# New slot tables, and SyncE instead of ScalarE issues the transfers of the maxima's rows

### What does this kernel compute?

```python
mod = (silu(c) @ wmod).reshape(16, 6, 1, -1)             # sa, ca, ga, sb, cb, gb
h = layernorm(x) * (1 + ca) + sa
qkv = einsum('bsh,oh->bso', layernorm(h)*ln_gamma + ln_beta, W_qkv) + b_qkv
probs = softmax(q @ k.T / sqrt(8)); ctx = probs @ v      # 16 heads
x = x + ga * (h + ctx @ W_out.T + b_out)
h = layernorm(x) * (1 + cb) + sb
gate_logits = h.mean(axis=1) @ gate_w.T + gate_b         # top 2 of 4 experts per sequence
# expert e (one of the two):
o = softmax(q_e @ k_e.T / sqrt(8)) @ v_e                 # 16 heads, q_e, k_e, v_e from h
y = layernorm(h + o @ ow_e.T + ob_e) * n1w + n1b
y = layernorm(y + relu(y @ l1w.T + l1b) @ l2w.T + l2b) * n2w + n2b
x = x + gb * sum_e gate_weight_e * y_e
```

### What does the change do?

Both tables of slots are new. The two transfers of the maxima's rows are issued by SyncE at the very start of its step, behind a wait for the row that ScalarE writes in the same step; ScalarE no longer issues them. Their wait on the row, their sources, targets and semaphore are the same.

```diff
 SLOTS_A = {
-    "last quad": 1, "v": 2, "context back": 3, "max turn": 5, "context turn": 7, "h turn": 8,
-    "q, k": 11, "out": 12, "x turn": 12,
-    "x norm": 0, "context": 2, "max row": 6, "max lanes": 7, "context out": 9, "h out": 9,
-    "q out": 12, "k out": 13, "x out": 14,
-    "vx": 3, "norm": 3, "h sums": 4, "divide": 5, "h norm": 6, "x sums": 10, "residual": 13,
-    "sums": 14, "sums join": 14, "token sums": 15,
+    "v": 0, "last quad": 1, "context back": 2, "max turn": 5, "context turn": 7, "h turn": 8, "q, k": 11,
+    "out": 13, "x turn": 14,
+    "x norm": 0, "context": 1, "max row": 4, "h out": 7, "context out": 11, "q out": 11,
+    "k out": 12, "x out": 14,
+    "vx": 1, "divide": 3, "h sums": 4, "h norm": 6, "norm": 7, "x sums": 12, "residual": 13, "sums": 15,
+    "sums join": 15, "token sums": 15,
 }
 SLOTS_F = {
-    "last quad": 1, "v": 2, "context back": 3, "x turn": 4, "max turn": 6, "context turn": 6, "hidden 0": 7,
-    "q, k": 8, "hidden 1": 10, "out": 10, "ffn 0": 15, "ffn 1": 15,
-    "context": 2, "x out": 5, "max row": 6, "max lanes": 7, "relu 0": 8, "q out": 9, "k out": 10,
-    "context out": 7, "relu 1": 13,
-    "last residual": 0, "last join": 3, "norm": 2, "vx": 3, "last norm": 6, "divide": 5,
-    "residual": 14, "sums join": 15,
+    "last quad": 1, "v": 2, "context back": 4, "x turn": 4, "max turn": 5, "context turn": 6, "hidden 0": 6,
+    "q, k": 8, "hidden 1": 11, "out": 13, "ffn 0": 15, "ffn 1": 15,
+    "context": 1, "x out": 3, "max row": 5, "context out": 5, "relu 0": 6, "q out": 9,
+    "k out": 11, "relu 1": 13,
+    "last residual": 0, "norm": 2, "vx": 3, "last join": 4, "divide": 4, "last norm": 6, "residual": 13,
+    "sums join": 14,
 }
...
             def body(f):                                   # SyncE
                 u, m = f.u, f.m
                 a, n = u + 3, (m + 3) % 2
+                if f.maxrow:
+                    sp.wait_ge(s_mrow, u + 2)
+                    for o in range(2):
+                        sp.dma_start(qst[(m + 1) % RING][P // 2 * o + SLOTS:P // 2 * o + LANES],
+                                     mrow[2 * PAIRS * o:2 * PAIRS * (o + 1)]).then_inc(s_mld, 16)
                 if f.stack:
                     sp.wait_ge(s_parts, a + 1)
...
                         a.activation(mrow[:], mT, ACT.Copy).then_inc(s_mrow, 1)     # ScalarE
-                    if due(f.maxrow, "max lanes", c):
-                        act.wait_ge(s_mrow, q + 1)
-                        for o in range(2):
-                            act.dma_start(qst[(m + 1) % RING][P // 2 * o + SLOTS:P // 2 * o + LANES],
-                                          mrow[2 * PAIRS * o:2 * PAIRS * (o + 1)]).then_inc(s_mld, 16)
```

### What does the profiler show before the change?

One profiled execution on the slowest core, in us unless ns is written; L12 is line 12 of the kernel. 1 busy time (PEld: TensorE's weight loads), 2 busy tenths in 40 slices (PEclk: granted clock), 3 DMA queues, 4 the chain that ended last, 5 costly groups with the idle time before them and its releaser, 6 DMA issues.

```text
span 945.6 us, 27219 instructions
## 1 busy us (share of the span) xinstructions
PE 790.8 (84%) x8012; PEld 424.7 (45%) x8012; DVE 718.8 (76%) x1794; ACT 637.0 (67%) x1350; POOL 554.2 (59%) x829
## 2 busy tenths in 40 slices
PE   1378788878687778799999999999999999999873
PEld 0223343434343334355555555555555555555542
DVE  3187999999878988688787787787787787788422
ACT  1216787777766767577777777777777777777750
POOL 4655667677643433357657657657657657655454
PEclk9999999999989999899999999999999999999995
DMA  6842433434234446456656656656656566563220
GB/s 194 313 141 79 138 101 116 122 109 126 80 102 140 126 127 182 133 163 196 184 165 191 180 171 187 178 170 190 176 180 185 172 181 189 166 180 110 69 72 6
DMA packets 189942, 141.55 MB, mean 150 GB/s; under 512 B 9508, under 2 KB 178596, under 8 KB 189876
## 3 DMA queue, kind: packets, MB, share of 16 engines
q1 hardware_dynamic: 187604, 139.43, 49.2%
q10 hardware_dynamic: 2272, 1.31, 0.5%
HBM read 99.50 MB, written 40.42 MB: 148 GB/s over the span
## 4 chain that ended last, share of the span: by engine, by line
PE 59%; issue 11%; DVE 11%; POOL 10%; ACT 5%; DMA 2%; POOLq 1%; ACTq 1%; SPq 0%; DVEq 0%
PE ps_c L924 15%; PE ps_t L951 15%; PE ps_f L1050 7%; PE ps_f L1044 7%; DVE nmax L823 5%; PE ps_m L1029 4%; PE ps_s L955 3%; PE ps_p L1005 2%; PE ps_p L995 2%; ACT csb L670 2%; ACT prob L650 2%; PE ps_f L988 1%; PE ps_p L1034 1%; POOL rem L545 1%; POOL parts L546 1%
## 5 line engine op out<-in xcount | busy, mean ns | idle before, releaser
L823 DVE TENSOR_REDUCE nmax<-ps_s 128x2 f32<-128x512 f32 x768 | 512.8, 684 | 135.7 <-PE ps_s L955 134.4
L650 ACT ACTIVATE prob<-ps_t 128x512 f32<-128x512 f32 x768 | 444.5, 601 | 191.6 <-PE ps_t L951 178.6
L951 PE MATMUL ps_t<-qst,kst 64*128 64x256 bf16 x1536 | 274.6, 276 | 61.5 <-DVE nmax L823 46.2
L955 PE MATMUL ps_s<-kst,qst 64*128 64x256 bf16 x1536 | 281.3, 281 | 8.6 <-DVE nmax L823 5.1
L924 PE MATMUL ps_c<-prob,vx 128*32 128x256 f32 x3072 | 209.1, 390 | 0.0
L951 PEld LDWEIGHTS ps_t<-qst,kst 64*128 64x128 bf16 x1536 | 96.6, 94 | 239.2 <-DVE nmax L823 105.3
L924 PEld LDWEIGHTS ps_c<-prob,vx 128*32 128x32 f32 x3072 | 81.9, 110 | 71.2 <-issue 25.2
L545 POOL TENSOR_TENSOR rem<-qk,parts 128x512 f32<-128x512 f32 x48 | 55.5, 1157 | 97.7 <-ACT parts L707 97.7
L955 PEld LDWEIGHTS ps_s<-kst,qst 64*128 64x128 bf16 x1536 | 96.2, 95 | 23.3 <-DVE nmax L823 14.9
L1044 PE MATMUL ps_f<-y1T,wp 128*128 128x256 f32 x256 | 71.0, 401 | 1.6 <-ACT hid L684 0.9
L1050 PE MATMUL ps_f<-wp,hid 128*128 128x128 f32 x512 | 67.4, 286 | 2.0 <-ACT hid L684 1.9
(11 more groups left out here) (129 smaller groups left out, 1122.0 us busy)
## 6 DMA issues: line engine op xcount, KB each, us to landing
qst<-qk_s SPq DMA_DIRECT2D x48, 512.0 KB, 4.1
kst<-qk_s SPq DMA_DIRECT2D x48, 512.0 KB, 5.1
wp<-wp_d SPq DMA_DIRECT2D x32, 579.0 KB, 4.1
qk_s<-parts SPq DMA_DIRECT2D x96, 192.0 KB, 2.0
qk_s<-parts SPq DMA_DIRECT2D x96, 128.0 KB, 2.0
rows<-row_d SPq DMA_DIRECT2D x32, 384.0 KB, 4.7
wq<-wq_d SPq DMA_DIRECT2D x32, 193.0 KB, 2.9
mod<-mod_s SPq DMA_DIRECT2D x16, 384.0 KB, 7.3
```

Of the source, the lines that this page charges most:

```text
L650: a.activation(prob[:, c % 8], ps_t[c % 2][:], ACT.Exp, scale=SCALE).then_inc(s_exp, 1)
L823: ve.tensor_reduce(nmax[:, (m if c >= LAG else m + 1) % 2, :, j], ps_s[c % 2][:].rearrange("p (t k) -> p t k", t=NT), AX.X, ALU.max, negat ...
L951: scored = te.matmul(ps_t[c % 2][:, t * S:(t + 1) * S], kst[m][rows_o, r, t * P:(t + 1) * P], qst[m][rows_o, r], start=True, stop=True)
L955: last = te.matmul(ps_s[c % 2][:, t * S:(t + 1) * S], qst[i][rows_o, r, t * P:(t + 1) * P], kst[i][rows_o, r], start=True, stop=True)
```

### How long did it take before?

| what | value |
|---|---|
| median of 3 runs | 948.56 us (948.01 to 950.02) |
| profiled execution, its own time | 947.45 us |
| its span | 945.6 us |
| granted TensorE clock, mean | 0.981 |
| busy over the span | PE 790.8, DVE 718.8, ACT 637.0, POOL 554.2 us |
| 166 to 242 us (attention), 76 us | PE 62.36, DVE 69.87, ACT 60.59, POOL 53.83 us |
| 360 to 900 us (experts), 540 us | PE 505.95, DVE 421.09, ACT 400.55, POOL 327.48 us |
| issues of the maxima's rows (`qst<-mrow`) | 96, on ScalarE's queue |
| load of `kst`, issue to landing | 5.1 us (median of 48) |

### What was predicted before the run?

TensorE was taken to bound the expert steps, VectorE and TensorE together the attention steps. 29 waits of 0.8 us make 23 us, less 5 us gained: 948.6 + 18 = 966 us, range 938 to 990 us.

### What happened to the run time?

Run time went up by 12.1%.

| what | before | after |
|---|---|---|
| median | 948.66 us (4 runs) | 1064.81 us (4 runs, 1061.96 to 1064.93) |
| ratio | | 1.1215, 95% interval 1.1193 to 1.1237 |
| span of the profiled execution | 945.6 us | 1060.2 us |
| granted TensorE clock, mean | 0.981 | 0.919 |
| mean length of an expert step | 17.64 us | 21.67 us |

The change costs 116 us. Step lengths are read from the timeline of ScalarE, from one copy of a row of maxima (`mrow`) to the next; in the kernel after, 25 steps from 417.69 to 959.53 us. The gate is worked out in two halves of the sequences. Up to the first step behind its second half the two traces are 3.5 us apart (the row at 393.36 before, at 396.81 after). From there to the last row of maxima, 27 steps on, it is 491.9 us before and 600.9 after, +109.0. So nearly all of it lies in the expert steps.

A forecast was written before the change was run, and what follows sets the result against it.

The forecast's parts named there:

- TensorE bounds the expert steps, and only what makes it wait counts: Expert stretch, 360 to 900 us: TensorE is busy 505.95 of 540 us, so it sets the time there.
- the later stores: Attention steps, without weight loads: the delay of 4 us fits in the slack.
- When the rows land: SyncE's loads in an expert step: rows issued near 714.5, taking 4.7 us, landing near 719.2.
- The load of the `kst` stack: Issued at 712.29 before the change; lands near 725 at 5.1 us, when its first reader is due too.
- The wait of 0.8 us per step: TensorE at "out": due at 718.4, rows land near 719.2, no catching up; 29 steps make 23 us.
- The clock: TensorE's granted clock in the expert steps: the prediction gave it no term and no time.
- The gain of the freed ScalarE and the denser slots, 5 us: 1.28 us of issue per step leaves ScalarE; with reordered attention copies, maybe about 5 us saved in all.
- The other side, 937 us if no wait arises: Shorter SyncE issues, rows landing a microsecond sooner, no wait: 12 us gained, 937 us; chance of faster by over 0.2%: 0.24.

### Why was the prediction wrong in size?

The forecast was 966 us (938 to 990); the kernel took 1064.8, against 948.7 before. The direction and the wait of the "out" product for the expert's rows were forecast; what that wait costs was not: +18 us were forecast and +116 came. The main cause, shown by putting two loads of SyncE in another order: the load of an expert's second weights and rows stood behind SyncE's new wait for the row of maxima, and this closed a ring with TensorE: row of maxima, loads, "out", next row of maxima. With those loads ahead of the wait, and all else as changed, the kernel took 931.4 us instead of 1064.8. With the issue back on ScalarE and the new tables kept it took 936.6, and with the issue moved and the old tables 1190.9.

- **TensorE bounds the expert steps, and only what makes it wait counts.** Right: 109 of the 115 us by which the spans differ came between the first and last row of maxima behind the gate, where "out" waited 28 of its 30 times for the rows. The steps before the gate, which do not wait for such loads, took the later stores without loss, as forecast: the row of maxima ahead of the gate was written at 371.11 us before and at 371.16 after. That held with the new tables; with the issue moved and the old tables that row came 16.5 us later.
- **When the rows land.** The forecast was 9.0 us from the end of the row of maxima (710.2) to the landing (719.2). Measured 9.68 us, to the start of "out". The two issues on SyncE took 1.39 us, not the 1.1 I had put, and the gaps between issues make up the rest. Small, but in the ring it is paid in every step. The load of the `kst` stack came later too (issued at 797.48, 11.2 us behind the row's end), and TensorE did not wait for it in the expert steps, as forecast.
- **The wait of 0.8 us per step.** This term is where the forecast failed. A step as long as the ring costs both ways of the ring less the old step. My 0.8 us was that sum with both ways read from the old order: 9.0 us to the landing, and from the start of "out" to the end of the next row an implied 9.44 (710.2 + 17.64 - 718.4). In the old order "out" stood ahead of slot 13, so its own 0.71 us was not on that second way; in the new table it is, and I left it out. With the clock held up by five useless products in the wait that way is 10.1 us (789.37 to 799.46). The landing 0.7 us later and the way back 0.7 us longer bring my 0.8 to 2.2 us; measured at full clock the step was 19.98 us, 2.34 above the old one, three times my 0.8.
- **The clock.** The forecast put it at nothing, without a reason. It is the other term that failed: 1.69 us in each expert step. A wait of 3.15 us brought the granted clock from 1.00 to 0.50, so that "out" took 1.22 us and a quad of values 1.94, and in two of three steps even the feed-forward products took 2.3 to 3.2 us instead of 2.05. With the useless products in the wait the kernel took 1024.9 us: 40 of the 116 us are this. TensorE's wait was 3 us and not 0.8 since it came to "out" 6.53 us after the end of the row (792.85), where I had put it at 8.2; 0.7 us of that is "out" itself, which no longer stands in this stretch, and the rest was not taken apart.
- **The gain of the freed ScalarE and the denser slots, 5 us.** Too small: the new tables with ScalarE still issuing gained 13 us, most of it in the expert steps (17.24 us a step instead of 17.64) rather than the attention steps. With the expert's weights and rows loaded ahead of the wait the whole change gains 18 us. What in the tables brings it was not taken apart.
- **The other side, 937 us if no wait arises.** Such a schedule exists: 936.6 us with the issue back on ScalarE, 931.4 us with the loads ahead of the wait. It does not come about with this order in SyncE's step.
- **The range, 938 to 990 us.** Its upper end left room for 0.8 us more in each of 29 steps. A fault in a ring repeats in every step; with the way back and the clock mis-sized a step lost 4.03 us, and 990 was too low.

### What carries over to other kernels?

When a wait is put at the head of an in-order queue of transfers, list all that stands behind it, and for each ask whether its reader leads back to the thing waited for. If it does, add up the whole ring, out and back, in the new order; where that ring is longer than the step, the step becomes as long as the ring. Slots and times of the old schedule leave out what the new order puts on the way, and what the wait does to the clock. A transfer that doesn't depend on the wait belongs ahead of it: here two loads in another order were worth 133 us. The Trainium skill, "DMA: Bandwidth & Descriptors", section "Rules for kernel authors", has the rule to issue a transfer early and to wait on its semaphore late; the kernel with the loads first agrees, 931.4 against 1064.8 us.

### What did the runs show of the hardware?

A stall of 3.15 us of TensorE cost more than itself: the granted clock was 0.50 in the 3 us behind it (796 to 799 us) and 0.59 from 820 to 824 us in the next step. The clock did not always fall at once: in 7 of 25 steps "out" still ran at full clock (0.71 us), and the lower clock came just behind it (0.56 from 840 to 843 us). 2.43 us of useless products in the same wait kept it at 1.00 and made the kernel 40 us faster. Filling an unavoidable wait can pay; here, taking the wait away was worth three times as much.
